# Last block's pair products turned on chip in place of a DRAM scratch, and its first half started earlier

**Profile.** The page is one execution under the profiler, slowest core; times in us unless marked ns, Lnnn a source line. Parts: engine busy times, 40 slices in busy tenths (PEclk is TensorE's granted clock), DMA queues, the critical chain, the costliest instruction groups (busy, mean ns, idle before and its releaser), DMA issues.

```text
span 369.3 us, 14692 instructions
## 1 busy us (share of the span) xinstructions
PE 324.7 (88%) x6156; PEld 298.8 (81%) x6156; DVE 244.0 (66%) x677; ACT 108.4 (29%) x228; POOL 267.7 (72%) x287
## 2 busy tenths in 40 slices
PE   0759756999999998999999988999799997999797
PEld 0748645999789986998789977998589986999586
DVE  3889956992769564983679384975369573992221
ACT  2355321243222403242223321342223312242201
POOL 6877777777777777777777777777777777777720
PEclk9996965999999999999999999999899999999999
DMA  6999612553243512453244424352244522521320
GB/s 165 280 250 293 218 56 77 164 142 107 64 153 94 179 52 90 151 146 97 71 154 109 157 65 139 95 186 58 64 152 95 173 71 63 158 72 50 106 65 11
DMA packets 32275, 45.16 MB, mean 122 GB/s; under 512 B 19157, under 2 KB 22945, under 8 KB 32262
## 3 DMA queue, kind: packets, MB, share of 16 engines
q1 hardware_dynamic: 22942, 26.98, 24.3%
q0 software_dynamic: 8960, 17.97, 17.4%
q10 hardware_dynamic: 360, 0.04, 0.1%
HBM read 37.88 MB, written 7.09 MB: 122 GB/s over the span
## 4 chain that ended last, share of the span: by engine, by line
PE 67%; DVE 11%; issue 8%; DMA 7%; POOL 4%; ACT 1%; SPq 0%; DVEq 0%; ACTq 0%
PE bank_oh L439 18%; PE bank_oh L440 16%; PE bank_c L422 13%; DVE onehot L707 7%; PE bank_x L404 6%; DMA stage<-tbl_dram 5%; POOL rows L380 4%; PE bank_m L447 3%; PE bank_m L448 3%; PE bank_m L451 3%; PE bank_m L497 2%; DMA rows<-tbl_dram,idx 2%; DVE tab_low L686 2%; PE bank_x L522 1%; DVE XT L724 1%
## 5 line engine op out<-in xcount | busy, mean ns | idle before, releaser
L380 POOL DMA_INDIRECT rows<-tbl_dram,idx x272 | 262.1, 964 | 83.7 <-issue 80.8
L707 DVE TENSOR_SCALAR onehot<-ids_b,row_id 125x256 fp32r<-125x256 int32 x576 | 179.9, 387 | 11.4 <-PE bank_oh L440 7.3
L439 PE MATMUL bank_oh<-onehot,tab_high 125*128 125x256 f32 x576 | 152.1, 301 | 20.9 <-DVE tab_low L686 10.6
L440 PE MATMUL bank_oh<-onehot,tab_low 125*128 125x256 f32 x576 | 145.1, 289 | 0.0
L439 PEld LDWEIGHTS bank_oh<-onehot,tab_high 125*128 125x128 f32 x576 | 113.5, 197 | 27.2 <-issue 14.5
L440 PEld LDWEIGHTS bank_oh<-onehot,tab_low 125*128 125x128 f32 x576 | 114.1, 198 | 0.0
L422 PE MATMUL bank_c<-XT 128*27 128x27 f32 x4096 | 58.7, 199 | 12.0 <-issue 5.5
L422 PEld LDWEIGHTS bank_c<-XT 128*27 128x27 f32 x4096 | 49.3, 109 | 23.4 <-issue 20.1
L573 ACT COPY XT<-bank_oh 128x256 f32<-128x256 f32 (+1 forms) x80 | 31.6, 482 | 94.1 <-PE bank_oh L440 94.1
L404 PE MATMUL bank_x<-ident,rows 128*128 128x128 f32 x272 | 44.8, 286 | 8.7 <-DMA rows<-tbl_dram,idx 5.7
L718 DVE COPY stage<-bank_c 128x432 f32<-128x432 f32 x32 | 19.0, 603 | 47.3 <-PE bank_c L422 45.2
(11 more groups left out here) (56 smaller groups left out, 237.4 us busy)
## 6 DMA issues: line engine op xcount, KB each, us to landing
prods_dram<-stage SPq DMA_DIRECT2D x7, 864.0 KB
rows<-tbl_dram,idx POOLq DMA_INDIRECT x272
ids_b<-ids_onehot_dram SPq DMA_DIRECT2D x8, 512.0 KB
stage<-tbl_dram SPq DMA_DIRECT2D x9, 448.0 KB
ids_b<-ids_onehot_dram SPq DMA_DIRECT2D x8, 384.0 KB
ids_b<-ids_onehot_dram SPq DMA_DIRECT2D x16, 128.0 KB, 3.2
stage<-prods_dram SPq DMA_DIRECT2D x56, 31.5 KB
xd_raw<-dense_t_dram SPq DMA_DIRECT2D x8, 128.0 KB
```

The source lines that it names most:

```text
L380: nc.gpsimd.indirect_dma_start(out=rows[:, j, at, :], out_offset=None, in_=tables[ROW_FEATS[at] - 1], in_offset=bass.IndirectOffsetOnAxis( ...
L439: nc.tensor.matmul(out, tab_high[0:KROWS, at, :], moving, start=(k == 0), stop=False)
L440: last = nc.tensor.matmul(out, tab_low[0:KROWS, at, :], moving, start=False, stop=(k == KTS[t] - 1))
L707: nc.vector.tensor_scalar(onehot[0:KROWS, at % OH_RING, :], ids_b[0:KROWS, t, :], row_id[KTS[t]][0:KROWS, k:k + 1], None, ALU.is_equal).th ...
```

**Old kernel.**

| what | value |
|---|---|
| time, median of 3 runs (lowest to highest) | 371.1 us (370.42 to 371.5) |
| the profiled execution: its own time | 371.36 us |
| its span in the trace | 369.3 us |
| TensorE matmul busy | 324.7 us (88%) |
| GpSimd busy | 267.7 us (72%), 262.1 us of it in 272 gathers |
| VectorE busy | 244.0 us (66%) |
| ScalarE busy | 108.4 us (29%) |
| chain that ended last | PE 67%, DVE 11%, issue 8%, DMA 7%, POOL 4% |

**Computes.**

```python
# 2048 samples; one dense row and 26 table rows of 128 floats each
e = stack([tbl_0[ids[:, 0]], ..., tbl_25[ids[:, 25]]], axis=1)
combined = concatenate([dense[:, None, :], e], axis=1)          # (2048, 27, 128)
inter = einsum('bfd,bgd->bfg', combined, combined)              # (2048, 27, 27)
iu, ju = triu_indices(27, k=1)
z = concatenate([dense, inter[:, iu, ju], dense], axis=1)       # 128 + 351 + 128 columns
h = maximum(z @ W_top1 + b_top1, 0)                             # 607 x 512
h = maximum(h @ W_top2 + b_top2, 0)                             # 512 x 256
y = h @ W_top3                                                  # 256 x 1
```

**Patch.** In the last block the products no longer go through DRAM. `square_last` waits for both banks of a half, has VectorE transpose them in 32x32 squares into `square` (one instruction for a half), and copies the pairs that are needed, side by side, into `packed` (three copies). `turn_last` transposes `packed` on TensorE in three pieces, and ScalarE or VectorE copies the result into `zt_last`. In TensorE's loop, for the last block alone, the turn of the first half and three of the four dense products stand between the row groups 2 and 3, layer 3 of the block before stands ahead of group 4, and the first quarter of layer 1 stands ahead of the last interactions. Dense products are made for both halves at once (256 columns). After the loop, layers 2 and 3 of both halves follow layer 1 of the second half. ScalarE's last step is written out behind its loop. The diff, cut to its core:

```diff
...
-        G_last = G_flat.rearrange("p (j g q) -> p j g q", j=2, g=FEATS)
+        square = spare[:, 0:at_z].rearrange("p (j e) -> p j e", j=2)
+        packed = sb("packed", [P, 2, (FEATS - 1) * WIDE])
...
-        bank_last = bank_m + bank_oh
+        bank_last = bank_oh + bank_m
...
-            write_last(0)
-            sp.wait_ge(z_low_ready, BLOCKS)
-            sp.wait_ge(g_last_out[0], 16)
-            for t in range(2):
-                read_products(sp, flat_last[0], zt_last[0], t, range(COLS), z_last_in[0])
             store_y(BLOCKS - 2)
-            write_last(1)
-            sp.wait_ge(g_last_out[1], 16)
-            read_products(sp, flat_last[1], zt_last[1], 0, range(COLS), z_last_in[1])
-            read_products(sp, flat_last[1], zt_last[1], 2, (0,), z_last_in[1])
-            sp.wait_ge(y_last, 2)
+            sp.wait_ge(y_last, 1)
             sp.dma_start(y[:, (BLOCKS - 1) * BLOCK:BATCH], y_row).then_inc(y_out, 16)
             sp.wait_ge(y_out, 16 * BLOCKS + 16)
...
-            pool.wait_ge(z_low_ready, BLOCKS)
-            pool.wait_ge(g_last_out[0], 16)
-            read_products(pool, flat_last[0], zt_last[0], 2, range(COLS), z_last_in[0])
-            pool.wait_ge(g_last_out[1], 16)
-            read_products(pool, flat_last[1], zt_last[1], 1, range(COLS), z_last_in[1])
...
-            def last_layers(j):
+            def turn_last(j):
 
                 if j == 0:
-                    pe.wait_ge(h1_low_ready, BLOCKS * 2)
+                    pe.wait_ge(*x_evacuated(BLOCKS - 1, 1, 1))
+                else:
+                    pe.wait_ge(*x_evacuated(BLOCKS - 1, 1, 3))
+                    pe.wait_ge(*x_evacuated(BLOCKS - 1, 1, 4))
+                for t in range(3):
+                    pe.wait_ge(packed_ready, 3 * j + t + 1)
+                    out = bank_x[j if t == 2 else 0]
+                    nc.tensor.transpose(out[0:Z_ROWS[t], t * SUB:(t + 1) * SUB],
+                                        packed[:, j, Z_FIRST[t] * WIDE:Z_FIRST[t] * WIDE + Z_ROWS[t]],
+                                        ident[:, :]).then_inc(z_turned, 1)
+            def dense_last(m):
+                if m == 0:
+                    pe.wait_ge(oh_evac, BLOCKS * OB + 2)
+                elif m == 2:
+                    pe.wait_ge(h2_ready, BLOCKS * 2)
+                elif m == 3:
                     pe.wait_ge(y_copied, BLOCKS)
-                    pe.wait_ge(g_evac, BLOCKS * 4 + 2)
-                outs = [b[:, 0:SUB] for b in bank_last]
-                for m, out in enumerate(outs):
-                    nc.tensor.matmul(out, w1_raw[:, 0, m * P:(m + 1) * P], xd_last[j], start=True, stop=False)
+                nc.tensor.matmul(bank_last[m][:, 0:BLOCK], w1_raw[:, 0, m * P:(m + 1) * P], xd_last,
+                                 start=True, stop=False, skip_group_check=True)
+            def pairs_last(j, m):
+                if j == 1:
+                    pe.wait_ge(h1_last_ready[m], 1)
                 for t, size in enumerate(Z_SIZE):
-                    pe.wait_ge(z_last_in[j][t], 16 * COLS)
-                    for m, out in enumerate(outs):
-                        last = nc.tensor.matmul(out, w1_raw[0:size, t + 1, m * P:(m + 1) * P],
-                                                zt_last[j][0:size, t, :], start=False, stop=(t == 2))
-                        if t == 2:
-                            last.then_inc(l1_last, 1)
+                    if m == 0 and t != 1:
+                        pe.wait_ge(z_last_ready[t // 2], j + 1)
+                    last = nc.tensor.matmul(bank_last[m][:, j * SUB:(j + 1) * SUB],
+                                            w1_raw[0:size, t + 1, m * P:(m + 1) * P],
+                                            zt_last[j][0:size, t, :], start=False, stop=(t == 2),
+                                            skip_group_check=True)
+                last.then_inc(l1_last, 1)
+            def layer2_last(j):
                 for m in range(HID2 // P):
                     mm = slice(m * P, (m + 1) * P)
+                    if j == 1:
+                        pe.wait_ge(h2_last_ready[m], 1)
                     for t in range(HID1 // P):
                         if m == 0:
                             pe.wait_ge(h1_last_ready[t], j + 1)
-                        last = nc.tensor.matmul(bank_x[m][:, 0:SUB], w2_raw[:, t, mm], h1_last[j][:, t, :],
-                                                start=(t == 0), stop=(t == HID1 // P - 1))
+                        last = nc.tensor.matmul(bank_c[m][:, j * SUB:(j + 1) * SUB], w2_raw[:, t, mm],
+                                                h1_last[j][:, t, :], start=(t == 0), stop=(t == HID1 // P - 1))
                     last.then_inc(l2_last, 1)
+            def layer3_last(j):
                 for m in range(HID2 // P):
                     pe.wait_ge(h2_last_ready[m], j + 1)
-                    last = nc.tensor.matmul(bank_c[j][0:1, 0:SUB], w3[:, m:m + 1], h2_last[j][:, m, :],
-                                            start=(m == 0), stop=(m == HID2 // P - 1))
+                    last = nc.tensor.matmul(bank_x[0][0:1, j * SUB:(j + 1) * SUB], w3[:, m:m + 1],
+                                            h2_last[j][:, m, :], start=(m == 0), stop=(m == HID2 // P - 1))
                 last.then_inc(l3_last, 1)
 
             def steps(n):
...
                 transpose_rows(n, 1, 1)
                 with pe.If(n > 0):
                     layer2(n)
-                for g in range(2, XB):
-                    transpose_rows(n, 1, g)
+                transpose_rows(n, 1, 2)
+                with pe.If(n > BLOCKS - 2):
+                    turn_last(0)
+                    for m in range(3):
+                        dense_last(m)
+                    pe.wait_ge(z_last_ready[1], 1)
+                transpose_rows(n, 1, 3)
+                with pe.If(n > BLOCKS - 2):
+                    layer3(n)
+                transpose_rows(n, 1, 4)
                 with pe.If(n > 0):
-                    layer3(n)
+                    with pe.If(n < BLOCKS - 1):
+                        layer3(n)
+                with pe.If(n > BLOCKS - 2):
+                    pairs_last(0, 0)
                 interactions(n, 1)
 
             pe.wait_ge(consts_ready, 2 + len(row_id))
             with pe.Fori(0, BLOCKS) as n:
                 steps(n)
+            pairs_last(0, 1)
+            pairs_last(0, 2)
+            turn_last(1)
+            dense_last(3)
+            pairs_last(0, 3)
+            for m in range(HID1 // P):
+                pairs_last(1, m)
             for j in range(2):
-                last_layers(j)
+                layer2_last(j)
+            for j in range(2):
+                layer3_last(j)
...
-            def copy_last(j):
-                act.wait_ge(l3_last, j + 1)
-                dst = y_row.rearrange("p (s j q) -> p j s q", s=COLS, j=2)[:, j]
-                src = bank_c[j][0:1, 0:SUB].rearrange("p (s q) -> p s q", s=COLS)
+            def z_from_psum(j, t0, t1):
+                act.wait_ge(z_turned, 3 * j + 3)
+                size = Z_ROWS[t0]
+                src = bank_x[j if t0 == 2 else 0][0:size, t0 * SUB:t1 * SUB].rearrange("p (t b) -> p t b", t=t1 - t0)
+                nc.scalar.copy(zt_last[j][0:size, t0:t1, :], src).then_inc(z_last_ready[t0 // 2], 1)
+            def relu_last_1(j, m):
+                act.wait_ge(l1_last, j * (HID1 // P) + m + 1)
+                nc.scalar.activation(h1_last[j][:, m, :], bank_last[m][:, j * SUB:(j + 1) * SUB],
+                                     ACT.Relu).then_inc(h1_last_ready[m], 1)
+            def relu_last_2(j, m):
+                act.wait_ge(l2_last, 2 * j + m + 1)
+                nc.scalar.activation(h2_last[j][:, m, :], bank_c[m][:, j * SUB:(j + 1) * SUB], ACT.Relu,
+                                     bias=b2_sb[:, m:m + 1]).then_inc(h2_last_ready[m], 1)
...
                 relu_h2(n - 1)
+                if last:
+                    act.wait_ge(z_low_ready, BLOCKS)
+                    z_from_psum(0, 0, 2)
+                    z_from_psum(0, 2, 3)
                 rows_to_xt(n, 1, 3)
...
+            with act.Fori(1, BLOCKS - 1) as n:
                 steps(n)
-            act.wait_ge(g_last_out[1], 16)
-            read_products(act, flat_last[1], zt_last[1], 2, (1, 2, 3), z_last_in[1])
-            act.wait_ge(y_out, 16 * BLOCKS)
-            copy_last(0)
+            steps(BLOCKS - 1, True)
+            for m in range(3):
+                relu_last_1(0, m)
+            z_from_psum(1, 2, 3)
+            relu_last_1(0, 3)
             for m in (0, 2):
-                act.wait_ge(l1_last, HID1 // P + m + 1)
-                nc.scalar.activation(h1_last[1][:, m, :], bank_last[m][:, 0:SUB],
-                                     ACT.Relu).then_inc(h1_last_ready[m], 1)
-            act.wait_ge(l2_last, 3)
-            nc.scalar.activation(h2_last[1][:, 0, :], bank_x[0][:, 0:SUB], ACT.Relu,
```

(120 more changed lines are left out.)

**Estimate beforehand.** GpSimd's gathers were taken to set the pace until 346.45 us. A tail of 7.1 us in place of 13.86 us, plus 0.7 us ahead, saves 7.4 us: 371.1 - 7.4 = 363.7 us, range 362.3 to 366.3 us.

**Effect.** The kernel now needs 0.58% less time.

| | median | lowest to highest | runs |
|---|---|---|---|
| before | 371.21 us | 370.42 to 371.88 | 6 |
| after | 368.75 us | 368.14 to 370.02 | 6 |

The ratio of after to before is 0.9942, with a 95% interval of 0.9921 to 0.9964: faster by 0.6%, about 2.5 us. The forecast was 363.7 us. The profiled execution after has a span of 366.3 us (368.14 us), against 369.3 us before.

What follows compares the result with a forecast made beforehand.

Steps and rivals of the forecast that it cites:

- GpSimd sets the pace up to the last gather: Up to the last gather, issued at 346.45 us: 272 gathers almost without a gap, untouched by the change; savings lie behind.
- the new branches cost nothing: In TensorE's loop: the added branches fall where TensorE waits for gathered rows, and were given no time.
- the last interactions end 0.7 us sooner: Last interactions: with layer 3 of block 6 ahead of group 4, they end some 0.7 us sooner than 353.86 us.
- a tail of 7.1 us in place of 13.86 us: From the last interactions' end to the last copy: the new steps together take 7.1 us in place of 13.86 us.
- transpose, packing, turn and copy, until TensorE goes on: Start of the tail: square transpose 1.2 us, three packing copies 0.75 us, TensorE's turn and copy out of PSUM 0.7 us.
- 12 pair products of the second half: In the tail on TensorE: 12 products at 0.45 us for four, 1.35 us.
- 16 products of layer 2: In the tail on TensorE: layer 2 for both halves, at 0.45 us for four, 1.8 us.
- layer 3, hand-overs, copy to y: End of the tail: layer 3, the last relu, the copy to y and hand-overs, 1.3 us.
- the DRAM reads hide behind TensorE's work: Behind the last interactions: TensorE's work covers the scratch reads, so removing them alone gains little.
- the early start takes work off: Behind the last interactions: starting the first half early is what takes work off the 13.86 us; no separate size given.
- a slow strided transpose is the way to the other side: After the last interactions: strided 32x32 transpose could take 9 us, not 1.2; kernel about 372 us; slower given 0.03.

**Why the prediction was wrong.**

**The main cause.** The change gains 2.5 us (371.21 to 368.75 us, ratio 0.9942, 0.9921 to 0.9964), about half of it by turning the products on chip and half by running layers 2 and 3 of both halves together. The forecast was 7.4 us, mainly because it priced TensorE's float32 products at half of what they take.

The first half of the gain: with the products turned on chip and the layers otherwise in the old order, nothing begun early, the kernel took 369.49 us, ratio 0.9968 (0.9953 to 0.9984). Little of that comes from a wait that is gone. In the kernel before, the piece of the second half's products that is needed first was back from DRAM 7.0 us after VectorE's copy, at 361.51 us, and TensorE needed it at 361.98 us; behind the last interactions the kernel became only 0.31 us shorter (13.86 to 13.55 us). From the issue of the last gather to the end of the last interactions it became 1.33 us shorter (7.41 to 6.08 us). There the kernel before had a granted clock of 0.50 from 350.1 to 352.4 us. With four unused products added to that kernel in TensorE's waits ahead, the clock stayed at 1.00 and the stretch was 6.81 us; the remaining 0.7 us are mostly shorter interactions, 2.48 us against 3.10 us, and why they are shorter is not shown.

The second half of the gain: with layers 2 and 3 of the two halves put together as well, the kernel took 368.37 us, ratio 0.9937 (0.9914 to 0.9959), and the stretch behind the interactions was 12.63 us in place of 13.55 us. The two intervals overlap slightly, the traces show the step. The new order was not run with the scratch kept. By an estimate from the trace before it needs the scratch gone: TensorE would have the first half's layer 1 and the second half's dense products done by about 359.4 us and wait some 2 us for the reads, more than the 0.92 us that the order gains. With the scratch kept and TensorE's dense work moved ahead of it, the kernel took 373.37 us, ratio 1.0091: TensorE waited 3.4 us for the reads and then ran at a granted clock of 0.54.

**Forecast: GpSimd sets the pace up to the last gather, and the new branches cost nothing. Right up to the last gather, wrong behind it.** The last gather was issued at 346.65 us against 346.45 us, while it varies from 345.64 to 347.33 us over the eight traces. But the work put into TensorE's loop is not free: in the trace after, the chain runs through TensorE without a gap from before the last gather to the end of the interactions. They end 6.37 us after that gather's issue, and 6.06 us after it with nothing begun early. In the kernel without the second half's square transpose, where the same work had been begun early, it was 7.26 us.

**Forecast: the last interactions end 0.7 us sooner, because layer 3 of block 6 goes ahead of row group 4. The size came out (0.84 us) by luck, the reason was wrong.** Layer 3 and the first quarter of layer 1 merely took its place: they run from 348.57 us until the interactions start at 350.6 us. With layer 3 back in its old place and nothing begun early, the interactions started sooner (350.26 us) and also ended sooner, at 352.74 us. What changed is their length: 2.4 to 2.5 us in the four timed kernels that turn on chip without added DRAM reads, against 3.1 to 3.2 us at the full granted clock in two with the scratch. In the kernel before they ran from 350.13 to 353.86 us, with layer 3's last product between them and the granted clock at 0.50 until 352.4 us.

**Forecast: a tail of 7.1 us in place of 13.86 us. This is where it failed: the tail is 11.75 us.** Term by term:

| term | forecast | measured |
|---|---|---|
| transpose, packing, turn and copy, until TensorE goes on | 2.65 us | 2.98 us (353.02 to 356.00) |
| fourth dense product and last quarter of the first half | left out | 1.10 us |
| 12 pair products of the second half | 1.35 us | 2.68 us |
| 16 products of layer 2 | 1.8 us | 3.57 us |
| layer 3, hand-overs, copy to y | 1.3 us | 1.42 us |
| sum | 7.1 us | 11.75 us |

Two thirds of the miss, 3.10 of 4.65 us, is one misreading: I priced float32 products at 0.45 us for four. The trace counts instructions, and each float32 product of 128 columns is two of them, so 0.45 us buys two products. The rows of before said so: layer 2 of one half has 2 x 4 = 8 products in the program, and its row read x16 and 1.80 us. A check was at hand as well: at my price one half's 16 layer-1 and 8 layer-2 products would have taken 2.7 us, and they took 5.6 us. The Trainium skill, "FP8 and Floating Point Precision", section "TensorE Precision Notes", says that true float32 takes four passes through the array. If each pass takes a cycle for a column, an estimate by that page is 512 cycles for 128 columns, 0.21 us at 2.4 GHz, and the trace agrees with 0.22 us for a product. The second miss, 1.10 us, is work that can't run before the turn in TensorE's order and was not counted. Inside the first term the square transpose took 1.87 us where two copies of 0.61 us had stood for it; shorter packing than assumed made up part of that.

**Forecast: the DRAM reads hide behind TensorE's work, so removing them alone gains little; the early start takes work off. The first was right for the tail alone, the second failed in the time.** The reads did hide, with 0.5 us to spare, and the tail became only 0.31 us shorter by the turn on chip. But that turn was worth about 1.2 us in all, half of the gain. The early start was worth nothing measurable: without it the ratio was 0.9937, with it 0.9942. It moves some 2 us of TensorE's work ahead of the interactions and shortens the tail by 0.88 us; it delays the interactions by 0.3 us or more, as said above. Behind them TensorE then runs dry for about 1 us (354.4 to 355.4 us) waiting for VectorE. With the second half's square transpose left out, the tail was 1.08 us shorter and the kernel took 367.68 us.

**Forecast: a slow strided transpose is the way to the other side.** It took 1.87 to 1.96 us, far from the 9 us named; it was somewhat dearer than forecast and on the path, but no threat.

What stays open: why the last interactions take 3.1 us in the kernels with the scratch. The first half's reads put back as traffic, about 1 us earlier against the interactions than in the kernels with the scratch, made them 0.3 us longer, of 0.7 us to explain, and filling TensorE's waits so that the granted clock stayed at 1.00 did not shorten them to 2.4 us. Open too is what the held clock is worth by itself: the 0.60 us won ahead of the interactions' end, where it was held, were lost again to the wait for the scratch.

**What to carry to other kernels.**

Price a product by the program's count, not by the trace's: divide a row's time by the number of matmul calls in the source, and check that the price rebuilds a stretch whose length is known. A transfer that TensorE's work just covers is a floor: what is taken out of the work that covers it turns into waiting (here 3.4 us and a lower clock) until the transfer goes too. A stretch compared between two traces is best counted from one event that both have, here the last gather's issue, since that event itself moved by up to 1.7 us from trace to trace. Moving work ahead of a point pays only if the engine really waits there and has something left to do behind it while another engine prepares the next operand.

**What the runs showed of the hardware.**

- VectorE's square transpose from PSUM, 864 elements at a stride of 27 floats on both sides, took 1.87 to 1.96 us, about 2.2 ns an element; a copy of 432 elements from the same banks took 0.61 us, 1.4 ns an element. The Trainium skill, "Vector Engine (DVE) Microarchitecture Reference", section "The reshape front-end and per-opcode configuration", has the transpose sustain one element per cycle and lane. That alone would let it be priced like a copy. Two copies move as many elements in 1.2 us; the transpose came out half as dear again, and the measurement decides. Which of the two strides or the source costs it was not tried.
- A DRAM round trip of 432 KB out and 126-row pieces back took 8.65 us: 2.46 us for the write, 2.4 us until the fourth read was issued on one queue at about 0.8 us each, and 3.71 us until it had landed. One part of that read landed 1.5 us after the others. In the kernel before, where no part came late, the trip took 7.0 us. The Trainium skill, "DMA: Bandwidth & Descriptors", section "Anatomy of one DMA — SWDGE (gpsimd) path", gives a fixed cost of about 2.0 us for a DMA on that path. The landings of GpSimd's reads here, 1.9 to 2.1 us in the kernel before, agree.
- A product in plain float32 stands in the trace as two instructions: the 8 products of layer 2 of one half as x16, 1.80 us, 0.22 us for a product of 128 columns. TensorE's float32 transposes stand as one each (three turns as x3), and so do the products of the split precision inside the loop, 0.12 us each on the chain for 256 columns.
- The last interactions, 128 products of 27 columns (256 instructions), took 2.4 us or 3.1 us at the same granted clock of 1.00, depending on what else the kernel did.
